# First tile of a cross-interaction network: the second group's odd chunks, and GpSimd's wait for a place, moved to later points

**Profiler page.** The page is one execution under the profiler, slowest core; times in us unless marked ns, Lnnn a source line. Parts: engine busy times, 40 slices in busy tenths (PEclk is TensorE's granted clock), DMA queues, the critical chain, the costliest instruction groups (busy, mean ns, idle before and its releaser), DMA issues. The chain is left out here.

```text
span 1267.8 us, 21957 instructions
## 1 busy us (share of the span) xinstructions
PE 1222.9 (96%) x5659; PEld 989.4 (78%) x5659; DVE 1093.6 (86%) x863; ACT 1045.5 (82%) x3730; POOL 931.1 (73%) x962
## 2 busy tenths in 40 slices
PE   6799999999999999999999999999999999999989
PEld 6477788877788777877778777887778777887777
DVE  2398899799979999799988999799997999889991
ACT  2388898899878998799978998799987999789961
POOL 7589887788886888588886888778886888873200
PEclk9799999999999999999999999999999999999999
DMA  6715556545555555555555556555555455553200
GB/s 190 210 28 78 80 81 81 81 23 72 79 78 78 81 80 59 52 61 80 76 81 79 67 40 73 73 75 80 81 81 72 24 74 78 79 80 12 42 17 1
DMA packets 778830, 90.61 MB, mean 71 GB/s; under 512 B 750504, under 2 KB 757160, under 8 KB 778496
## 3 DMA queue, kind: packets, MB, share of 16 engines
q1 hardware_dynamic: 768190, 84.42, 49.3%
q0 software_dynamic: 10240, 2.58, 1.7%
q10 hardware_dynamic: 322, 2.82, 0.6%
HBM read 76.47 MB, written 8.72 MB: 67 GB/s over the span
## 5 line engine op out<-in xcount | busy, mean ns | idle before, releaser
L640 ACT ACTIVATE scaled<-ring,x0r 128x128 f32<-128x128 f32 x3456 | 967.5, 489 | 137.3 <-PE ring L959 107.9
L813 DVE TENSOR_REDUCE x<-scaled 128x64 f32<-128x2560 f32 x256 | 718.7, 2808 | 0.1
L955 PE MATMUL ring<-W1h,x1h 128*128 128x512 f32 (+1 forms) x1280 | 544.8, 426 | 25.9 <-ACT scaled L640 18.9
L959 PE MATMUL ring<-W1h,x1l 128*128 128x512 f32 (+1 forms) x1280 | 496.5, 388 | 0.0
L956 PE MATMUL ring<-W1l,x1h 128*128 128x512 f32 (+1 forms) x1280 | 494.8, 387 | 0.0
L476 POOL DMA_INDIRECT emb<-in_tables,idx x320 | 315.3, 985 | 80.2 <-issue 76.8
L796 DVE TENSOR_TENSOR scaled<-ring,x0r 128x512 f32<-128x512 f32 x384 | 262.6, 684 | 110.3 <-PE ring L959 105.6
L955 PEld LDWEIGHTS ring<-W1h,x1h 128*128 128x128 f32 x1280 | 241.7, 189 | 104.6 <-ACT scaled L640 46.6
L488 POOL TENSOR_TENSOR moved<-moved 128x512 f32<-128x512 f32 (+1 forms) x217 | 281.6, 1298 | 19.0 <-DMA moved<-rows 17.4
L959 PEld LDWEIGHTS ring<-W1h,x1l 128*128 128x128 f32 x1280 | 240.9, 188 | 49.8 <-DVE x1l L769 0.4
L956 PEld LDWEIGHTS ring<-W1l,x1h 128*128 128x128 f32 x1280 | 242.0, 189 | 42.3
(11 more groups left out here) (85 smaller groups left out, 553.1 us busy)
## 6 DMA issues: line engine op xcount, KB each, us to landing
moved<-rows SPq DMA_DIRECT2D x96, 512.0 KB, 5.9
moved<-rows SPq DMA_DIRECT2D x93, 78.0 KB
rows<-emb SPq DMA_DIRECT2D x96, 72.0 KB
emb<-in_tables,idx POOLq DMA_INDIRECT x320
moved<-rows SPq DMA_DIRECT2D x64, 40.0 KB
W<-in_w SPq DMA_DIRECT2D x1, 2496.0 KB
W<-in_w ACTq DMA_DIRECT2D x1, 2496.0 KB
x0r<-rows SPq DMA_DIRECT2D x120, 19.5 KB, 8.5
```

Source lines behind the costliest of these rows:

```text
L640: last = nc.scalar.activation(scaled[:, i % 2, pair, :, j2], ring[u % RING][:, (f - a) * CROSS:(f - a + 1) * CROSS], ACT.Copy, scale=x0r[: ...
L813: nc.vector.tensor_reduce(x2[:, i % X2_RING, cols], scaled[:, i % 2, :, cols, :].rearrange("p q m j -> p m q j"), AX.XY, ALU.add).then_inc ...
L955: nc.tensor.matmul(dst, x1h[:, g % 2, c], W1h[:, w], start=True, stop=False)
L959: nc.tensor.matmul(dst, x1l[:, g % 2, c], W1h[:, w], start=False, stop=True).then_inc(unit_made, 1)
```

**Old kernel.**

| What | Before |
|---|---|
| Median of 3 runs (lowest to highest) | 1271.28 us (1271.23 to 1272.72) |
| Profiled execution, its time | 1269.58 us |
| Profiled execution, span | 1267.8 us |
| TensorE matmul busy | 1222.9 us (96%) |
| VectorE busy | 1093.6 us (86%) |
| ScalarE busy | 1045.5 us (82%) |
| GpSimd busy | 931.1 us (73%) |
| 40 to 50 us: TensorE busy, granted clock, DMA share, GB/s | 4.59 us, 0.87, 0.69, 208 |
| 50 to 60 us: the same | 6.34 us, 0.61, 0.89, 295 |
| 60 to 70 us: the same | 10.00 us, 1.00, 0.48, 160 |

**Reference program.**

```python
x0 = inputs; xk = inputs            # (batch, 39, 16)
for W in [f0, f1, f2]:
    z = einsum('bfd,bgd->bfgd', x0, xk).reshape(b, f * g, d)
    xk = einsum('bpd,pm->bmd', z, W)       # 128 outputs
    outs.append(xk)
z = sum(concatenate(outs, axis=1), axis=-1)
h = maximum(concatenate([z, dense_ctx], axis=1) @ W_top1 + b_top1, 0)
h = maximum(h @ W_top2 + b_top2, 0)
y = h @ W_top3
```

**Patch.** In the first tile, the first group's slots get tables of their own for the second group's odd chunks: chunk 1 goes from the prologue of ScalarE and VectorE into slot 1, chunk 5 from slot 1 into slot 2, and the matmuls of chunks 0, 1, 2, 3 and 5 move by one unit. As ScalarE's prologue no longer holds chunk 1, the load of W2 that it issues there follows `x1h` directly. In all tiles, where GpSimd makes two even chunks (4 and 6) in one slot, the wait for chunk 4's place comes behind the spread, and chunk 6's product comes ahead of the split of chunk 4.

```diff
-FIRST_LAYER_AT_FIRST = {1: {4: 0, 6: 1, 8: 2}, 2: {0: 3, 1: 4, 2: 5, 4: 6}}
+FIRST_LAYER_AT_FIRST = {1: {5: 0, 7: 1, 9: 2}, 2: {1: 3, 3: 4, 4: 5, 5: 6}}
...
+HIGH_ODD_AT_FIRST = {(1, 0): 1, (1, 6): 3, (2, 1): 5, (3, 3): 1}
+LOW_ODD_AT_FIRST = {(1, 0): 1, (1, 4): 3, (2, 0): 5, (3, 4): 1}
...
                     for o in made[0:1]:
                         make_product(ta, ga, o)
-                        if o in even:
+                        if o in even and len(even) == 1:
                             pair_place_free(ta, ga, o)
...
                     make_spread(t, i)
-                    for o in even[0:1]:
-                        high_pair(ga, o)
+                    if len(even) == 1:
+                        high_pair(ga, even[0])
+                    elif even:
+                        pair_place_free(ta, ga, even[0])
                     for o in made[1:2]:
                         make_product(ta, ga, o)
+                    if len(even) == 2:
+                        high_pair(ga, even[0])
...
             high_x1(0, 0)
-            high_odd(0, 1, 1)
             act.wait_ge(w1_low, UNITS)
             act.dma_start(W2[:], w2).then_inc(w1_in, 16)
...
-                        if (j, u) in HIGH_ODD_AT:
-                            o = HIGH_ODD_AT[j, u]
+                        odd_at = HIGH_ODD_AT_FIRST if first and g == 0 else HIGH_ODD_AT
+                        if (j, u) in odd_at:
+                            o = odd_at[j, u]
...
             sum_x1(0, 0)
-            low_odd(0, 1, 1)
...
-                        if (j, step) in LOW_ODD_AT:
+                        odd_at = LOW_ODD_AT_FIRST if first and g == 0 else LOW_ODD_AT
+                        if (j, step) in odd_at:
```

More of the change, by code:

```diff
@@ L853, in body @@
                                 sum_x1(t + (g + 1) // GROUPS, (g + 1) % GROUPS)
-                        if (j, step) in LOW_ODD_AT:
+                        odd_at = LOW_ODD_AT_FIRST if first and g == 0 else LOW_ODD_AT
+                        if (j, step) in odd_at:
                             go = g + 1 + (j == 3)
                             if go < GROUPS or left:
-                                low_odd(t + go // GROUPS, go % GROUPS, LOW_ODD_AT[j, step])
+                                low_odd(t + go // GROUPS, go % GROUPS, odd_at[j, step])
                         if not left and (i, step) in SPLIT_LOW_AT:
```

**Forecast.** TensorE, busy 96% of the span, was taken to set the time. Up to 7.6 + 2 = 9.6 us could go; GpSimd's lead, cut to 3 to 5 us by the W2 load, left 5.5 us net: 1265.8 us, range 1262.0 to 1269.2.

**Effect.** New time over old: 1.0136, so slower.

The changed kernel takes 1289.49 us (median of 4 runs, 1286.97 to 1291.19), the kernel before 1271.99 us beside it. The ratio is 1.0136, with a 95% interval of 1.0117 to 1.0155: 17.5 us slower, where 5.5 us faster were forecast.

The account below looks back on a forecast made before the run.

Parts of the forecast that it names:

- the spread's move: Tiles after the first: the spread no longer waits for chunk 4's place, 80 us in 24 waits; counted as nothing.
- The forecast gain of 5.5 us: First tile: net of up to 9.6 us saved on TensorE, less what GpSimd and the W2 load hold back.
- ScalarE's wait of 9.9 us in the prologue: Before chunk 1 of the second group; its removal would end TensorE's 7.6 us wait at the first slot.
- the W2 load: First tile: issued near 41.4 us instead of 51.24 us, it lands the second group 2 to 4 us later.
- The 2 us that were counted for the clock: After TensorE's first-slot wait: about ten matmuls at 0.63 instead of 0.39 us, some 2 us to save.
- the way to a slower kernel: First tile: W2 load goes first, second group about 8 us late, 1274 us; slower by over 0.2% given 0.04.

**Why the prediction was wrong.**

**The main cause.** The kernel went from 1271.99 to 1289.49 us because GpSimd makes the spread (one 0.74 us product in each slot) ahead of its wait for chunk 4's place, and no longer behind it. Its later work then lies earlier against VectorE, and GpSimd's products and splits fall on the instructions in which VectorE makes the low parts of chunks 3 and 5, which TensorE needs for these chunks' matmuls. Such a low part subtracts one SBUF operand from another; it takes 0.68 us alone, and 2.24 us when GpSimd's product overlaps it. TensorE then waits for it, 0.96 us at a typical place of chunk 5, and chunk 5 has 9.6 of the 9.8 us of such waits; before, there were none. With GpSimd's order changed alone the kernel took 1289.65 us, with the first tile's new places alone 1271.17 us, and with the whole change but the spread put back behind the wait 1271.8 us.

**That it is the two operands, and not lateness.** When the low part was made by an instruction of the same size at the same place that reads one operand from SBUF (the subtraction left out), each of the 93 took 0.67 to 0.69 us, one of them with GpSimd's product starting 0.10 us after it, and the kernel took 1263.63 us. It is not the kind of instruction either: VectorE's multiply of a PSUM by an SBUF operand has the same size and reads one operand from SBUF, and all 384 of the changed kernel took 0.67 to 0.69 us, though 213 of them overlap arithmetic of GpSimd. And a useless multiply added to GpSimd where the spread had been brought the changed kernel from 1289.49 to 1278.21 us. The Trainium skill, SBUF — State Buffer, section "Who interferes with whom", says that a VectorE instruction with two inputs in SBUF contends with a GpSimd instruction that reads SBUF, and one with at most one such input, outside the two-port modes, does not. The trace agrees: 2.24 us with two operands, 0.67 us with one, beside the same GpSimd product.

**The step that failed.** I took the spread's move as worth nothing, because it only filled idle time of an engine that was ahead (80 us in 24 waits). The idle time cost nothing, but its end fixed when GpSimd's next work ran. The kernel before already had 88.4 us of low parts where 93 x 0.68 = 63.2 us would do; most of the excess lay on chunk 1, whose low part TensorE did not wait for. The change did not create the collision, it moved and enlarged it: from 160 us on, the excess on chunk 1 fell from 20.8 to 12.0 us, that on chunks 3 and 5 rose from 3.2 to 27.7 us. So the term put at nothing measured some 17 us. The mean of 951 ns beside a minimum of 670 ns was there to be read before.

**The first tile.** The forecast gain of 5.5 us was to come from here. That ScalarE's wait of 9.9 us in the prologue, and with it TensorE's of 7.6 us, would go was right: TensorE's busy time from 40 to 50 us rose from 4.59 to 9.22 us. The term that was mis-sized is the W2 load, which ScalarE now issues at 42.40 us instead of 51.24 us. I estimated that it would delay the second group by 2 to 4 us; GpSimd's first product started at 55.61 us instead of 46.71 us, 8.9 us later, and in the four other kernels that load W2 early at 51.54 to 54.77 us. In the kernel with GpSimd's order changed alone, which loads W2 late, it started at 46.54 us; no run moved this load by itself. ScalarE then stood 6.1 us before chunk 1 at its new place, and TensorE 3.0 us in slot 1 for chunk 0. The 2 us that were counted for the clock did not come: the mean granted clock from 40 to 100 us was 0.89, and 0.91 before. At the second tile the changed kernel was 0.87 us behind, and the first tile's part by itself changed nothing that could be measured (ratio 0.9997, interval 0.9979 to 1.0016). I had named this course (the second group some 8 us late, ScalarE standing in slot 1, the clock falling there) as the way to a slower kernel, with 1274 us; it happened, and cost only the hoped-for gain. The traces differ here: in the five kernels with the new places the second tile started at 204.23 to 209.43 us, in the two with the old ones at 207.63 and 208.56 us.

**What stays open.** TensorE's waits for the low parts are 9.8 us of the 18.8 us that arise after the first tile. Its waits for ScalarE's part of the ring rose from 9.4 to 13.4 us, most of it at the starts of tiles, where ScalarE stands up to 4.15 us for nothing that the profile shows. Together these are about the 13.7 us that TensorE stands longer; why the second kind rose was not separated. The other 5.1 us are TensorE's busy time: matmuls that restart after a wait are drawn longer (0.50 instead of 0.39 us), and an additional stretch of half clock (1.2 GHz), 3.4 us long (granted clock 0.50), began at 949.18 us, at the end of a TensorE wait of 2.27 us at the start of a tile, and matmuls took 0.63 us in it; after waits of 2.50 and 2.20 us at two other tiles' starts the clock did not fall. The whole loss went with the spread put back behind the wait (1271.8 us), and with one operand in place of two (1263.63 us).

**What to carry to other kernels.**

A wait of an engine that is ahead costs nothing, but it decides when that engine's next instructions run; before filling it, look at what those instructions will lie on. On VectorE, look for instructions with two SBUF operands whose mean is far above their minimum: they mark a collision with GpSimd that may be harmless only because nobody waits for them. And a load issued early need not be free when the transfers on the critical path are in flight at that moment: here they landed 4.8 to 8.9 us later in the five kernels that issued it early.

**What the runs showed of the hardware.**

- VectorE's 128x512 subtraction of two SBUF operands took from 0.67 to 2.83 us in the changed kernel, and over 0.75 us only beside arithmetic of GpSimd. Instructions with one operand from SBUF stayed put beside the same GpSimd work: the multiply by a PSUM operand took 0.69 us at most, and the 128x2560 sum 2.80 to 2.82 us.
- Starting first did not spare a subtraction. Six low parts of chunk 5 started 0.38 to 0.43 us ahead of GpSimd's product; they took 2.24 to 2.28 us, the products 1.29 to 1.31 us, and the one that started at 856.21 us ended after its product (858.45 against 857.90 us). The Trainium skill, SBUF — State Buffer, section "SBUF: two separate sides", says that whichever starts first gets the shared ports for the whole instruction; by the starts that this profile shows, it was not so here.
- A low part that began during a gather's instruction on GpSimd (844.91 us, the gather from 844.16 to 845.10 us) took the usual 0.68 us. In the trace of the kernel before, 32 low parts began so and met no arithmetic of GpSimd; they took 0.67 to 0.69 us.
